# A graph kernel's edge pass: the receiver's linear term moved from the sums into the message, with a table that holds the node pass's result

**Trace summary.** How to read it: one execution, slowest core, us unless ns; L and a number is a source line. 1 busy time by engine, 2 the same in 40 slices (tenths; PEclk the granted TensorE clock), 3 DMA queues, 4 the chain that set the end, 5 groups by cost and what they waited for, 6 DMA issues and landing times.

```text
span 1518.3 us, 34851 instructions
## 1 busy us (share of the span) xinstructions
PE 1445.0 (95%) x8704; PEld 1246.4 (82%) x8704; DVE 1287.0 (85%) x4128; ACT 1142.2 (75%) x2760; POOL 1152.0 (76%) x1427
## 2 busy tenths in 40 slices
PE   2799999999999987999999999999999999999994
PEld 2698998998998976888888888888888888888883
DVE  4899999999999957888888888888888888888881
ACT  1699999999999965777777777777777777777772
POOL 0677777777877876788888888888888888888722
PEclk9699999999999998999999999999999999999997
DMA  3455555555555563343434434333333443444200
GB/s 80 153 204 200 208 200 200 212 198 203 209 196 209 204 228 104 116 116 116 119 111 114 116 113 113 115 114 116 116 115 115 117 117 116 117 119 119 91 16 13
DMA packets 166068, 210.91 MB, mean 139 GB/s; under 512 B 19710, under 2 KB 116217, under 8 KB 166026
## 3 DMA queue, kind: packets, MB, share of 16 engines
q1 hardware_dynamic: 144074, 162.88, 32.7%
q0 software_dynamic: 21952, 47.55, 10.5%
HBM read 123.96 MB, written 90.27 MB: 141 GB/s over the span
## 4 chain that ended last, share of the span: by engine, by line
PE 92%; DVE 2%; issue 2%; DMA 1%; POOL 1%; ACT 1%; SPq 1%; DVEq 0%; POOLq 0%
PE bank L573 12%; PE bank L614 8%; PE bank L617 7%; PE bank L611 7%; PE bank L608 7%; PE bank L607 7%; PE bank L582 6%; PE bank L711 6%; PE bank L699 5%; PE bank L674 3%; PE bank L592 3%; PE bank L594 3%; PE bank L593 3%; PE bank L556 3%; PE bank L564 3%
## 5 line engine op out<-in xcount | busy, mean ns | idle before, releaser
L464 POOL DMA_INDIRECT y<-nout,oidx x196 | 223.3, 1139 | 49.0 <-issue 46.0
L456 POOL DMA_INDIRECT rows<-table,idx x196 | 187.9, 958 | 59.7 <-issue 59.7
L607 PE MATMUL bank<-comb_lo,agg_hi 128*128 128x384 f32 x588 | 221.3, 376 | 0.8 <-ACT bank L885 0.8
L456 POOL DMA_INDIRECT hs<-table,idx x196 | 192.8, 984 | 29.4 <-issue 10.0
L385 POOL TENSOR_TENSOR runs<-nx,b_all 128x512 f32<-128x512 f32 x98 | 125.5, 1281 | 114.6 <-DVE nx L1081 114.6
L573 PE MATMUL bank<-w_sb,nut 128*128 128x128 f32 x1568 | 202.0, 282 | 1.5 <-ACT nut L806 1.5
L573 PEld LDWEIGHTS bank<-w_sb,nut 128*128 128x128 f32 x1568 | 183.9, 193 | 19.8 <-issue 10.0
L611 PE MATMUL bank<-comb_hi,agg_lo 128*128 128x384 f32 x588 | 198.2, 337 | 0.0
L608 PE MATMUL bank<-comb_hi,agg_hi 128*128 128x384 f32 x588 | 198.1, 337 | 0.0
L791 ACT ACTIVATE nh<-nx,nms,nrs 128x128 f32<-128x128 f32 x392 | 161.8, 483 | 1.1 <-DVE nms L1054 0.5
L614 PE MATMUL bank<-comb_sd,agg_sd 128*128 128x384 f32 x392 | 158.1, 485 | 0.0
(11 more groups left out here) (184 smaller groups left out, 4192.1 us busy)
## 6 DMA issues: line engine op xcount, KB each, us to landing
table<-rows SPq DMA_DIRECT2D x98, 512.0 KB, 2.7
rows<-in_x SPq DMA_DIRECT2D x98, 256.0 KB, 3.1
y<-nout SPq DMA_DIRECT2D x98, 256.0 KB, 2.7
inv<-inv_row SPq DMA_DIRECT2D x49, 256.0 KB, 5.0
keepm<-keepm_row SPq DMA_DIRECT2D x49, 256.0 KB, 5.8
attr<-in_edge_attr SPq DMA_DIRECT2D x48, 256.0 KB
keep<-keep_row SPq DMA_DIRECT2D x49, 128.0 KB, 3.6
reset<-reset_row SPq DMA_DIRECT2D x49, 128.0 KB, 4.6
```

What stands on the lines that cost most here:

```text
L456: pool.indirect_dma_start(out=to[:, s, j, :], out_offset=None, in_=of, in_offset=bass.IndirectOffsetOnAxis(ap=idx[:, s, which, j:j + 1], a ...
L464: pool.indirect_dma_start(out=out, out_offset=bass.IndirectOffsetOnAxis(ap=oidx[:, c % 4, j:j + 1], axis=0), in_=eout[:, c % 2, j, :], in_ ...
L607: pe.matmul(acc[:, 0:SCALERS * P], hi, w_lo, start=False, stop=False, skip_group_check=True)
```

**Old kernel.**

| | before |
|---|---|
| median of 3 runs | 1519.05 us (1518.92 to 1519.62) |
| profiled execution, its own time | 1520.14 us |
| its span | 1518.3 us |
| busy: PE / DVE / ACT / POOL | 95% / 85% / 75% / 76% |
| chain of waits | PE 92%, DVE 2%, issue 2%, DMA 1% |
| granted clock, mean | 0.979 of full |

**Task.**

```python
# layer 0, with h = relu(layernorm(x))
m = concat([h[dst], h[src]]) @ W_pre.T + b_pre           # one message per edge
mx, mn, s1, s2 = segment_max/min/sum(m), segment_sum(m * m)   # by dst
std = sqrt(relu(s2 / deg - mean * mean) + 1e-5)
agg = concat([mx, mn, mean, std])
out = concat([h, agg, agg * log(deg + 1), agg / log(deg + 1)]) @ W_post.T + b_post
x = x + out @ W_lin.T + b_lin
# layer 1
h = relu(layernorm(x))
agg = segment_mean(edge_attr, dst)
x = x + relu(concat([h, agg]) @ W1 + b1) @ W2 + b2
```

**Patch.** The receiver's term goes into the message: a second float32 matmul (`wd_t`, the receiver's half of W_pre) adds to the sender's in the same bank, and its three products a tile in `layer0` are gone, with the low part `hdl` and its weights. The table holds (h, x1), x1 being the node pass's own result, which has the direct term `h @ comb_x` and the value for no edges; `acc_seed` subtracts what x1 holds too much. The table row is therefore stored at step c instead of c - 2, and x has a buffer of its own. Transposes of sender and receiver, and the message, are made for chunk k+2 instead of k+1, and the order within an edge step changes on PE, ACT and DVE. GpSimd's edge steps are written out one by one in place of a loop: the DMAs take their index columns straight from `index`, the copies of them are gone, and `copy_factors` is on VectorE.

```diff
-    nh, nx = rows[:, :, :, 0:P], rows[:, :, :, P:2 * P]
+    nh, nx1 = rows[:, :, :, 0:P], rows[:, :, :, P:2 * P]
+    nx = sb("nx", [P, 4, TILES, P])
...
 # SyncE, node step: the table's store
-                c = k + 2
+                c = k
                 if node(c):
...
+                    sp.wait_ge(sem("n_x1"), c + 1 + NU * i)
...
 # GpSimd
+            def go(n, c, name, count):
+                if name:
+                    pool.wait_ge(sem(name), count)
+                if c >= 1:
+                    pool.wait_ge(sem(f"e_paused{n}"), c)
+                pool.tensor_tensor(pause_go[:, n:n + 1], eps_col[:], eps_col[:], ALU.add).then_inc(sem(f"e_paused{n}"), 1)
+
+            def column(which, c, j):
+                return index[:, which, 2 * c + j // 2, j % 2:j % 2 + 1]
...
             def edge_step(k, i):
                 if edge(k + 3):
-                    gather_rows_of(k + 3, i)
-                    pool.wait_ge(sem("e_idx"), k + 4 + EU * i)
-                    go(0)
-                    gather(k + 3, (0, 1), i)
-                if edge(k + 2):
-                    copy_factors(k + 2, i)
...
+                    gather(k + 3)
                 if edge(k - 2):
...
+                    scatter(k - 2)
-            run_passes(pool, node_step, edge_step)
+            run_passes(pool, node_step, edge_step, edge_loop=False)
...
 # TensorE, layer0
                 pe.matmul(acc[:, 0:SCALERS * P], agg_sd[:, c % 2, cols], comb_sd[:].rearrange("p s f -> p (s f)"),
-                          start=False, stop=False, skip_group_check=True)
-                for h, w in ((hdt, comb_h_lo), (hdl, comb_h_hi), (hdt, comb_h_hi)):
-                    mm = pe.matmul(acc[:, 0:SCALERS * P], h[:, c % 2, cols], w[:].rearrange("p s f -> p (s f)"),
-                                   start=False, stop=(w is comb_h_hi and h is hdt), skip_group_check=True)
-                mm.then_inc(sem("e_layer0"), 1)
+                          start=False, stop=True, skip_group_check=True).then_inc(sem("e_layer0"), 1)
...
-            def sender_part(c, i):
+            def messages(c, i):
...
-                pe.matmul(bank[3 + c % 2][:], ws_t[:], hst[:, c % 2, :], start=True, stop=True).then_inc(sem("e_b_psum"), 1)
+                pe.matmul(bank[3 + c % 2][:], ws_t[:], hst[:, c % 2, :], start=True, stop=False)
+                pe.wait_ge(sem("e_hdt"), c + 1 + EU * i)
+                pe.matmul(bank[3 + c % 2][:], wd_t[:], hdt[:, c % 2, :], start=False, stop=True).then_inc(sem("e_b_psum"), 1)
...
 # TensorE, edge step
-                if ahead:
-                    turn_sender(k + 1, i)
-                    turn_receiver(k + 1, i)
                 if have:
+                    layer0(k, 0, i)
                     turn_attr(k, i)
-                if ahead:
-                    sender_part(k + 1, i)
+                if edge(k + 2):
+                    turn_sender(k + 2, i)
                 if have:
-                    pe.wait_ge(sem("e_hdl"), k + 1 + EU * i)
-                    layer0(k, 0, i)
                     layer0(k, 1, i)
+                if edge(k + 2):
+                    turn_receiver(k + 2, i)
                 if behind:
-                    turn_normed(k - 1, i, not ahead)
+                    turn_normed(k - 1, i, not edge(k + 2))
                 if have:
                     layer0(k, 2, i)
                 if behind:
                     hidden(0, 7, k - 1, i)
                     hidden(1, 1, k - 1, i)
+                if edge(k + 2):
+                    messages(k + 2, i)
                 if have:
                     layer0(k, 3, i)
...
 # VectorE, edge step
-                if have:
-                    scan_attr(k, i)
+                if ahead:
+                    scan_sum(k + 1, i)
                 if edge(k - 2):
                     outputs(k - 2, i)
+                if ahead:
+                    scan_squares(k + 1, i)
                 if behind:
                     factors(k - 1, i)
+                if edge(k + 2):
+                    copy_factors(k + 2, i)
+                if ahead:
+                    square_mean(k + 1, i)
                 if have:
                     mix(k, 0, i)
...
```

More of the change, by code:

```diff
@@ L90, in build @@
     part_sum = sb("part_sum", [P, SCALERS, P])
-    comb_h_hi = sb("comb_h_hi", [P, SCALERS, P], F32R)
-    comb_h_lo = sb("comb_h_lo", [P, SCALERS, P], F32R)
     ws_t = sb("ws_t", [P, P])
+    wd_t = sb("wd_t", [P, P])
     comb_x = sb("comb_x", [P, P])
@@ L170, in build @@
     rows = sb("rows", [P, 4, TILES, 2 * P])
-    nh, nx = rows[:, :, :, 0:P], rows[:, :, :, P:2 * P]
-    hd, xd = nh, nx
+    nh, nx1 = rows[:, :, :, 0:P], rows[:, :, :, P:2 * P]
+    hd, xd = nh, nx1
+    nx = sb("nx", [P, 4, TILES, P])
     xdc = sb("xdc", [P, 2, TILES, P])
@@ L178, in build @@
     inv = sb("inv", [P, 4, CHUNK])
-    idx = sb("idx", [P, 4, 2, TILES], I32)
     stats_go = sb("stats_go", [P, 1])
-    gather_go = sb("gather_go", [P, 6])
-    pause_go = sb("pause_go", [P, 3])
-    oidx = sb("oidx", [P, 4, TILES], I32)
+    pause_go = sb("pause_go", [P, 6])
     factor = sb("factor", [P, 4, 3, TILES])
@@ L186, in build @@
     nht = hst
-    hdt = sb("hdt", [P, 2, CHUNK], F32R)
-    hdl = sb("hdl", [P, 2, CHUNK], F32R)
+    hdt = sb("hdt", [P, 2, CHUNK])
     bsq = sb("bsq", [P, 2, CHUNK])
@@ L200, in build @@
     part2 = sb("part2", [P, 2, P])
-    x1 = nx1
+    x1 = nx[:, 0:2]
+    off2 = nx[:, 2]
     h2 = nh2
@@ L224, in build, with run_passes @@
     TURNS = 5
-    def run_passes(eng, node_step, edge_step, first_step=N_LO):
+    def run_passes(eng, node_step, edge_step, first_step=N_LO, edge_loop=True):
         for k in range(first_step, N_LOOP):
@@ L236, in run_passes @@
                 edge_step(k - N_HI + 1, 0)
+        if not edge_loop:
+            for k in range(0, E_HI):
+                edge_step(k, 0)
+            return
         for k in range(0, E_LOOP):
@@ L301, in node_step @@
                     if c >= 4:
-                        sp.wait_ge(sem(f"n_tabled{c % 4}"), 16 * (c // 4) + 16 * i)
-                        sp.wait_ge(sem("n_turn1"), c - 3 + NU * i)
+                        sp.wait_ge(sem("n_norm1"), c - 3 + NU * i)
+                        sp.wait_ge(sem("n_norm1_act"), c - 3 + NU * i)
+                        sp.wait_ge(sem("n_norm1_pool"), c - 3 + NU * i)
                         sp.wait_ge(sem("n_xc"), c - 3 + NU * i)
                     sp.dma_start(nx[:, c % 4], node_rows(x, c, i)).then_inc(sem(f"n_in{c % 4}"), 16)
-                c = k + 2
+                c = k
                 if node(c):
@@ L384, in node_step @@
                         pool.wait_ge(sem("weights_in"), 16 * 13)
-                    pool.tensor_tensor(nx1b[:, c % 4], nx1[:, c % 2], b2_all[:], ALU.add).then_inc(sem("n_x1b"), 1)
+                    pool.tensor_tensor(nx1b[:, c % 4], nx1[:, c % 4], b2_all[:], ALU.add).then_inc(sem("n_x1b"), 1)
                 c = k + 2
@@ L393, in node_step @@
                     pool.wait_ge(sem("n_rs1"), c + 1 + NU * i)
+                    if c >= 4:
+                        pool.wait_ge(sem(f"n_tabled{c % 4}"), 16 * (c // 4) + 16 * i)
+                        pool.wait_ge(sem("n_turn1"), c - 3 + NU * i)
                     pool.tensor_tensor(nxc[:, c % 2], nx[:, c % 4], lone_const[:], ALU.add).then_inc(sem("n_xc"), 1)
@@ L399, in node_step, with gather_tile, gather @@
                     last.then_inc(sem("n_norm1_pool"), 1)
[L401 to L422, removed]
-                s = c % 4
-                pool.wait_ge(fixed, 1)
+            def go(n, c, name, count):
[6 more added lines that the diff above has]
+                return index[:, which, 2 * c + j // 2, j % 2:j % 2 + 1]
+            def gather_tile(c, j):
+                s = c % 4
+                for which, to, of in ((0, hs, table_halves), (1, rows, table)):
+                    pool.indirect_dma_start(
+                        out=to[:, s, j, :], out_offset=None, in_=of,
+                        in_offset=bass.IndirectOffsetOnAxis(ap=column(which, c, j), axis=0)).then_inc(sem(f"e_gathered{s}"), 16)
+            def gather(c):
+                s = c % 4
                 if c == 0:
@@ L430, in gather_rows_of @@
                     pool.wait_ge(sem("n_turn1"), NODE_CHUNKS)
-                    pool.wait_ge(sem("n_xc"), NODE_CHUNKS)
+                    pool.wait_ge(sem("n_mv2"), NODE_CHUNKS)
+                    pool.wait_ge(sem("n_norm2"), NODE_CHUNKS)
+                    pool.wait_ge(sem("n_x1b"), NODE_CHUNKS)
                 if c >= 4:
-                    pool.wait_ge(sem(f"e_gathered{s}"), 16 * 2 * TILES * (c // 4) + 16 * 2 * TILES * i)
-                    pool.wait_ge(sem("e_turned_s"), c - 3 + EU * i)
@@ L437, in gather_rows_of @@
[L437 to L458, removed]
@@ L460, in scatter @@
-            def scatter(c, i):
+                    pool.wait_ge(sem(f"e_gathered{s}"), 16 * 2 * TILES * (c // 4))
+                    pool.wait_ge(sem("e_turned_s"), c - 3)
```

(139 more changed lines are left out.)

9 lines of the change are left out of this document (1 added, 8 removed).

**After the run.** Change in run time: -4.1%.

The kernel after takes 1455.28 us (median of 4 runs, 1454.69 to 1459.61), against 1519.09 us before, measured beside it. The ratio is 0.9586, 95% interval 0.9567 to 0.9604: 63.8 us faster. The profiled execution's span is 1452.9 us, 65.4 less than before.

What follows compares the result with a forecast made beforehand. The prediction took TensorE to bound the edge pass, falling from 18.6 to about 17.4 us a chunk: 1519 - 56 + 10 (8 at the seam, 2 in the node pass) gives 1473 us, between 1452 and 1496.

Steps and rivals of the forecast that it cites:

- TensorE fills the edge pass, and VectorE fits: Edge pass: TensorE busy 400.00 of 400.00 us, about 18.6 us a chunk; VectorE, 15.6 us a chunk, loses a 0.68 us pass.
- 2.1 us go, 0.95 come, 56 us in all: TensorE, edge chunk: twelve sums matmuls go (2.1 us), one message matmul comes (0.95); 49 times 1.15 is 56 us saved.
- GpSimd near 17 us, just under TensorE: GpSimd, edge chunk: copies of 0.87, 0.35 and 0.2 us go, leaving it near 17 us, under TensorE's 17.4.
- Two chunks ahead gives nothing: Edge pass: working two chunks ahead removes waits where TensorE had hardly any, so it was given no gain.
- 8 us at the seam between the node pass and the edge pass, for a table stored two node steps later, and 2 in the node pass: Seam: first gather waits for the later x1 table, 8 us added; node pass: two more VectorE waits, 2 us.
- The way to a slower kernel: Edge pass: new order stalls TensorE 1.7 us a chunk, 83 us in all, about 1556 us; chance of slower 0.07.
- the forecast sum of 46 us: Whole kernel: 56 us saved in the edge pass less 10 us added at seam and node pass, 1519 to 1473 us.

**Why the prediction was right, and where its terms were off.**

**The main cause.** The kernel is 63.8 us faster because TensorE, which set the time of an edge chunk, has 1.30 us less of matmuls in it: three products a tile out of the sums (0.54 us a tile, 2.16 a chunk), one float32 matmul of 0.86 us into the message. The chunk went from 18.56 to 17.23 us. With only the matmuls swapped and GpSimd's steps shortened, a run that leaves the receivers' direct term out of its result, it went to 17.30. Where the new kernel leaves out the receiver's matmul, and one scatter in four so that GpSimd keeps up, most chunks take 16.35 us instead of 17.22. The gain is there in full only because GpSimd's steps were shortened too: with its old steps put back into the new kernel the chunk takes 18.10 us and the kernel 1496.87 us, with TensorE waiting for gathers. GpSimd's new steps alone, in the kernel before, gave 1518.09 us, no gain at all. Each part is worth what the other leaves it.

**"TensorE fills the edge pass, and VectorE fits."** Right. TensorE was busy 400.00 of 400.00 us in the middle of the pass, before and after, and with GpSimd relieved alone nothing moved. VectorE's work is 15.4 us a chunk after (356.69 of 400 us), and it fitted into chunks of 16.44 us where TensorE and GpSimd had less to do.

**"2.1 us go, 0.95 come, 56 us in all."** Right in kind, a little low in size. The three products came to 2.16 us a chunk, not 2.1. The message matmul was read from a distance that spanned it and the product behind it, less a product's usual 0.17; that gave 0.95, and it measures 0.86 between two of its kind. The sender's matmul that was read stood right behind ScalarE's pass over the sender and behind transposes, and cost 0.09 us more there. The net is 1.30 us instead of 1.15, and 1.33 was measured: 64 us over 48 steps, 66.5 with the first and last ones.

**"GpSimd near 17 us, just under TensorE."** Right, and closer than it sounds. With the receiver's matmul left out, the new kernel gained only 7.4 us and stood at 17.10 us a chunk, with TensorE waiting for gathers; without one scatter in four as well it fell to 16.44. GpSimd's pace is 17.1 to 17.2 us against TensorE's 17.23. The new profile's chain of waits runs through GpSimd (39%), though TensorE has no gap: with two limits some 0.1 us apart, the chain alone does not tell which one sets the time.

**"Two chunks ahead gives nothing."** Nearly. The swap with GpSimd's new steps, but one chunk ahead and with the old table, took 1460.67 us, 5.4 more than the whole change, and the intervals of the two just touch. One chunk ahead, the sender's matmul starts right behind ScalarE's pass over the sender and behind transposes, and costs 0.95 us to the next start; two chunks ahead, in the new order, it costs 0.86. The chunk is 17.30 us without and 17.23 with it, 3 us over the pass; the rest lies in its first and last chunks, less 3 us that the later table store costs at the seam.

**"8 us at the seam between the node pass and the edge pass, for a table stored two node steps later, and 2 in the node pass."** This is the step that missed. The first gather starts 6.9 us later (549.6 and 556.5 us), about as forecast, but the first chunk ends only 2.7 us later. Before, TensorE stood idle twice at the seam, the second time for the last node's output, which VectorE made late; after, it waits once for long. The waits of before and of after, between 552 and 605 us:

```profile
565.30 1.11 PE L639 MATMUL bank<-ident,hs 128*128 128x128 f32 x4 [4.32 <-DMA rows<-table,idx]
...
579.78 2.92 PE L626 MATMUL bank<-comb_sd,ident 128*128 128x384 f32 x4 [7.64 <-DVE nout L1071]
```

```profile
568.53 1.12 PE L608 MATMUL bank<-ident,hs 128*128 128x128 f32 x4 [12.74 <-DMA rows<-table,index]
...
579.84 0.66 PE L608 MATMUL bank<-ident,hs 128*128 128x128 f32 x4 [2.74 <-DMA rows<-table,index]
...
587.27 1.56 PE L595 MATMUL bank<-comb_sd,ident 128*128 128x384 f32 x4 [0.78 <-DVE nout L1052]
```

Idle of 4.3 and 7.6 us before became 12.7, 2.7 and 0.8. So 4 us of the later gather filled a gap that was there: before, TensorE waited up to 579.8 us for the last node's output; after, that output was made from 586.5 us on, and TensorE turned and multiplied a second chunk in the meantime. The node pass cost nothing: the third output from its end starts at 555.4 us before and 554.4 after. Against the forecast sum of 46 us the span fell by 65.4: 10.5 us more in the pass, 7.3 ahead of its first chunk, 1.6 behind its last. These misses all go one way and add up, so the time lies 18 us under the forecast and only 3 us inside its range.

**The way to a slower kernel** (1.7 us of waits a chunk from the new order) did not come: between 800 and 1200 us TensorE's matmuls show no wait.

The Trainium skill, *Trainium Kernel Development and Optimization*, section Performance Expectations, says that matmul busy time is a bad metric for how close a kernel is to its roofline, because matmuls are pipelined. This trace agrees that it tells little: a product of 0.34 us starts 0.17 us after the one before it, and TensorE reads 400.00 of 400.00 us busy at 18.56, 17.23 and 16.44 us a chunk alike.

**What to carry to other kernels.**

Read a matmul's price from the distance between two starts of its own kind, not from its busy time and not across a change of kind. Before taking work from the limiting engine, find the pace of the next one: here GpSimd's old steps would have kept 42 of the 64 us, and an engine that shows no waits may have room or none, which only a run with its work changed tells. A delay at a seam is not added whole where the engines already stand idle there.

**What the runs showed of the hardware.**

GpSimd's pace is no fixed sum. With its old steps in the new kernel its gathers came 18.1 us apart. With its old steps and only the matmuls swapped they came 18.4 us apart up to the twenty-fifth chunk, where it fell behind a TensorE of 17.3 us, and 17.9 from there on. The copy of the scatter's indices took 0.91 us in the median before, and 0.19 with its old steps in the new kernel. Before, it stood beside VectorE's scan (timeline, start and length first):

```profile
1000.91 1.28 DVE L1267 TENSOR_TENSOR_SCAN runs<-keep,runs,bsq 128x512 f32<-128x512 bf16 x1
1001.22 0.94 POOL L420 COPY oidx<-index 128x4 int32 x1
1002.11 0.67 DVE L1171 TENSOR_TENSOR agg_lo<-mean_b,agg_hi 128x512 fp32r<-128x512 f32 x1
1002.25 0.58 POOL L443 TENSOR_TENSOR gather_go<-eps_col 128x1 f32<-128x1 f32 x1
```

The copy ends at 1002.16 and the scan at 1002.19; the one-element sum behind it, 0.19 us elsewhere, takes 0.58 and ends at 1002.83, the VectorE subtraction beside it at 1002.78. Both VectorE operations read two SBUF operands. The Trainium skill, *SBUF — State Buffer*, section Who interferes with whom, says that such an instruction contends with a GpSimd instruction that reads SBUF. The trace agrees in these two places; no run here took the VectorE operations away, so it stays a reading. GpSimd can have slack that its waits do not show: before, its idle time was nearly all issue, and yet its new steps gave it 1.95 us of waits a chunk at the same 18.56 us. Whether the slowed operations hid it was not tested.

The granted clock falls at the seam between the two passes, with TensorE idle: it is 0.50 of full (1.2 GHz) between 560 and 570 us after, where TensorE had been idle since 555.8 us, and 0.73 in the mean before, where it had worked up to 561.0 us. Stretches of ten us, before and then after:

```profile
560.00:570.00 10.00, 5.68 (x20) 3.89 (x19) 0.48 (x2) 2.76 (x5) 8.06 (x13) 0.73 1.03 350
```

```profile
560.00:570.00 10.00, 1.47 (x7) 1.47 (x8) 0.00 (x0) 0.32 (x1) 8.10 (x13) 0.50 0.60 194
```
